# Another placing of the side work in an attention stage on five engines

## The chip, the cores and the metric

The kernel runs on one NeuronCore of a Trainium2 chip. The metric is the device time of one execution in microseconds (us). TensorE (PE in the profile) multiplies matrices and writes to PSUM; VectorE (DVE), ScalarE (ACT) and GpSimd (POOL) work on what it leaves there or in SBUF; SyncE (SP) issues the DMAs. Each engine takes its own instructions in program order and waits for the others by semaphores.

## The reference

16 sequences of 512 tokens with 128 features pass through half a mixture-of-experts layer, causal attention with 16 heads of 8 features and a linear bias on distance, and half a mixture-of-experts layer again, all in fp32.

```python
def reference(x, Wq, bq, Wk, bk, Wv, bv, Wo, bo, Wr, We):          # x: [16, 512, 128]
    x = x + 0.5 * ffn(layernorm(x), Wr, We)
    x = x + attn(layernorm(x), Wq, bq, Wk, bk, Wv, bv, Wo, bo)
    x = x + 0.5 * ffn(layernorm(x), Wr, We)
    return x

def attn(x, ...):                                                   # H = 16 heads of 8
    q, k, v = x @ Wq + bq, x @ Wk + bk, x @ Wv + bv
    scores = einsum('bthd,bshd->bhts', q, k) / sqrt(8) + slope[h] * -abs(s - t)
    scores = where(s > t, -inf, scores)
    out = einsum('bhts,bshd->bthd', softmax(scores), v)
    return out.reshape(Bb, Ss, Dd) @ Wo + bo

def ffn(x, Wr, We):                      # 8 experts, the best two per token, capacity 193
    top_vals, top_idx = top_k(einsum('btd,ed->bte', x, Wr), 2)
    ...
    return einsum('btk,btkd->btd', softmax(top_vals), gathered)
```

## The kernel before

`macaron` runs three stages one after the other: `moe_layer` ("moe1"), `attention`, `moe_layer` ("moe2"). Only `attention` matters here. It works in steps; `all_steps` (L760) runs b from -3 to 16, the middle ones in a loop. Step b does work for several sequences at once: it forms the attention of sequence b, finds the row maxima of sequence b + 1, projects and splits q and k of sequence b + 2, and normalises sequence b + 3.

A step has four groups g (four heads each), and a group has eleven units n = 0 to 10. All engines follow the same walk (`walk`, L773), so that each engine's own program order comes from three tables.

- **The two score streams.** In unit n, PE takes the bf16 scores for the maximum (L884 and L887, 512 columns in all, or 384 for n = 4 to 7) into a ring of three PSUM banks `att_max`, and DVE reduces them (`find_max`, L1093) into `att_neg_max`. In units 0 to 9, PE then takes the bf16 scores for the exponential (L906) into another ring of three, `att_exp`, and ACT exponentiates them into `att_probs` (L986). The scores of the maximum use 64 rows of PE's array and those of the exponential the other 64.
- **The ring.** PE may fill bank m % 3 when the reduction that used it last is over. There are 44 maximum units in a step, and m starts again at 0 in each; so unit 0 of a step waits for the last but one reduction of the step before (m = 42), unit 1 for the last one (m = 43), and unit 2 for an older one (m = 41). Everywhere else a unit waits for the reduction three units back.
- **PV.** POOL masks `att_probs` above the diagonal (L1058, after exponentials 3, 7 and 9 of a group: one, two and one instruction). The product with v (`weigh_values`, L922) of the group before is taken in four pieces j = 0 to 3 of 512, 384, 256 and 128 columns, in fp32 with four heads in the four column strips of the array. `PV_AFTER` says after which unit each piece comes. Piece 0 waits for all four masks of its group. After piece 3 of an odd group ACT copies the result to `att_oT` (`copy_values`, L997).
- **Side work.** One PSUM bank, `att_side`, serves ten kinds of work in turn: turning the normalised input (`turn_h`), `project_q`, `project_k`, `project_v`, the transposed maxima (`shift_lo`, `shift_hi`), turning the two halves of the result (`turn_o0`, `turn_o1`), `turn_o` and `output`. `SIDE_WORK[g]` says after which unit each comes. PE writes the bank and ACT or DVE reads it; PE may write again when it has been read. DVE reads `project_v` (L1127), `output` (L1135) and `turn_o0`/`turn_o1` (L1143, L1145), ACT the others. All are fp32 and use the whole array, but for the two shifts.
- **Splits.** `PREPARE` says after which unit POOL (DVE for the first k) splits q and k into three bf16 parts (`split_q0` to `split_q3`, L807, L810, L814, L817; k alike). SP stores the parts to DRAM and loads them, stacked, for the next steps.

At a unit's end `walk` calls the PV piece first and the side work second.

## Time and profile before

| what | us |
|---|---|
| median of 3 runs | 884.57 |
| lowest, highest | 882.65, 884.86 |
| the profiled execution: time, span of its instructions | 882.65, 880.9 |
| PE busy, of the span | 806.4 (92%) |
| DVE busy, of the span | 737.7 (84%) |
| ACT busy, of the span | 630.7 (72%) |
| POOL busy, of the span | 537.1 (61%) |
| granted TensorE clock, mean | 0.954 of full speed |

The attention stage lies between about 170 and 713 us. Its steps b = 0 to 14 have both score streams; they are read best one by one, since the stretches before and after them have other limits. A wait is charged in the profile to the instruction in front of which its engine sat idle. PE's busy time is that of pipelined matmuls whose ends are modelled, so that it needs a second look where it seems full.

### The profile page before, as it was taken

The page shows a single profiled execution, that of the slowest core. Times are in us where ns is not written, and L with a number is a line of the kernel's source. Part 1 is how long each engine was busy: PE and PEld are TensorE (multiplying, and loading weights), DVE is VectorE, ACT ScalarE, POOL GpSimd, SP SyncE. Part 2 cuts the span into 40 slices and gives each one's busy share as a digit, 9 for nine tenths or more (in the row PEclk, how much of TensorE's full clock was granted, in tenths as well). Part 3 has the DMA queues.
Part 4 walks back from the last instruction along what each step waited for, and adds up shares of the span by engine and source line. Part 5 has one row for each costly group of instructions (what it writes and reads, how often), then busy time and mean ns, then how long its engine had stood idle before and what let it go on. Part 6 is the DMA issues. An engine that isn't in the chain of part 4 may idle for free. (4 is left out here: it accounts for less than half of the span.)

```text
span 880.9 us, 23978 instructions
## 1 busy us (share of the span) xinstructions
PE 806.4 (92%) x6498; PEld 386.5 (44%) x6498; DVE 737.7 (84%) x2534; ACT 630.7 (72%) x1538; POOL 537.1 (61%) x838
## 2 busy tenths in 40 slices
PE   4999999539899999999999999999999967999997
PEld 3445444114344444444444444444444334454543
DVE  4899999349889999998998999999899226999996
ACT  3677777311688888888888888888878835777775
POOL 3688888432655764665575476466553323888887
PEclk9999999755899999999999999999999987999999
DMA  6600000043222332332242133233221000101011
GB/s 173 114 0 0 0 0 0 2 161 121 101 101 71 137 110 68 115 119 96 74 139 95 67 132 108 66 115 125 94 76 36 2 23 3 37 24 36 24 36 37
DMA packets 57044, 62.50 MB, mean 71 GB/s; under 512 B 6752, under 2 KB 50656, under 8 KB 56864
## 3 DMA queue, kind: packets, MB, share of 16 engines
q1 hardware_dynamic: 56992, 61.86, 21.7%
q8 instruction: 26, 0.43, 0.2%
q14 instruction: 26, 0.21, 0.1%
HBM read 32.23 MB, written 29.36 MB: 70 GB/s over the span
## 5 line engine op out<-in xcount | busy, mean ns | idle before, releaser
L1093 DVE TENSOR_REDUCE att_neg_max<-att_max 128x1 bf16<-128x512 f32 (+3 forms) x704 | 404.5, 635 | 42.1 <-PE att_max L887 41.9
L986 ACT ACTIVATE att_probs<-att_exp 128x512 f32<-128x512 f32 x640 | 340.9, 599 | 68.5 <-PE att_exp L906 66.8
L1058 POOL TENSOR_SCALAR_AFFINE_SELECT att_probs<-att_probs 128x512 f32<-128x512 f32 x256 | 157.1, 634 | 165.6 <-ACT att_probs L986 163.0
L906 PE MATMUL att_exp<-att_q_st,att_k_st 53*128 53x512 bf16 (+3 forms) x1024 | 207.5, 301 | 0.5 <-ACT att_probs L986 0.5
L884 PE MATMUL att_max<-att_k_st,att_q_st 51*128 51x384 bf16 (+2 forms) x768 | 182.5, 284 | 12.2 <-DVE att_neg_max L1093 6.8
L359 ACT ACTIVATE moe_scaled<-moe_hi,moe_gates 128x128 f32<-128x128 f32 x512 | 145.4, 369 | 67.2 <-PE moe_hi L306 64.2
L922 PE MATMUL att_pv<-att_probs,att_v 128*32 128x512 f32 (+3 forms) x2048 | 190.3, 444 | 2.1 <-POOL att_probs L1058 2.1
L519 DVE SCALAR_TENSOR_TENSOR x<-moe_lo,moe_gates,x 128x128 f32 (+1 forms) x512 | 160.4, 339 | 13.9 <-PE moe_lo L300 13.0
L887 PE MATMUL att_max<-att_k_st,att_q_st 64*128 64x128 bf16 x1024 | 166.5, 223 | 0.1
L884 PEld LDWEIGHTS att_max<-att_k_st,att_q_st 51*128 51x128 bf16 x768 | 71.5, 96 | 179.1 <-DVE att_neg_max L1093 137.3
L300 PE MATMUL moe_lo<-moe_we,moe_hT 128*128 128x512 f32 x256 | 136.2, 614 | 0.0
L306 PE MATMUL moe_hi<-moe_we,moe_hT 128*128 128x512 f32 x256 | 132.7, 600 | 0.0
L396 POOL TENSOR_TENSOR moe_part<-moe_scaled 128x256 f32<-128x256 f32 x128 | 94.1, 735 | 37.1 <-ACT moe_scaled L359 34.3
L887 PEld LDWEIGHTS att_max<-att_k_st,att_q_st 64*128 64x128 bf16 x1024 | 89.4, 97 | 0.7 <-DVE att_neg_max L1093 0.2
L306 PEld LDWEIGHTS moe_hi<-moe_we,moe_hT 128*128 128x128 f32 x256 | 49.5, 193 | 62.9 <-issue 59.3
L906 PEld LDWEIGHTS att_exp<-att_q_st,att_k_st 53*128 53x128 bf16 x1024 | 67.8, 94 | 11.7 <-ACT att_probs L986 8.8
L410 POOL TENSOR_TENSOR x<-x,moe_part 128x128 f32 (+1 forms) x128 | 58.6, 457 | 12.6 <-DVE x L519 12.5
L337 ACT ACTIVATE moe_hn<-x,moe_nmr,moe_rstd 128x128 f32 (+1 forms) x128 | 52.7, 493 | 16.6 <-DVE moe_nmr L453 16.5
L922 PEld LDWEIGHTS att_pv<-att_probs,att_v 128*32 128x32 f32 x2048 | 40.6, 108 | 49.3 <-issue 38.8
L300 PEld LDWEIGHTS moe_lo<-moe_we,moe_hT 128*128 128x128 f32 x256 | 44.7, 195 | 31.8 <-issue 23.0
L403 POOL TENSOR_TENSOR moe_part<-moe_part 128x128 f32<-128x128 f32 x128 | 58.2, 454 | 0.2
L389 POOL TENSOR_TENSOR moe_rstd<-moe_veps,f_consts 128x4 f32<-128x4 f32 x32 | 32.5, 1016 | 40.4 <-DVE moe_veps L448 36.9
(81 smaller groups left out, 864.6 us busy)
## 6 DMA issues: line engine op xcount, KB each, us to landing
qk_parts<-att_parts SPq DMA_DIRECT2D x32, 384.0 KB, 2.8
att_q_st<-qk_parts SPq DMA_DIRECT2D x64, 192.0 KB
att_k_st<-qk_parts SPq DMA_DIRECT2D x64, 192.0 KB
qk_parts<-att_parts SPq DMA_DIRECT2D x32, 256.0 KB, 2.3
x<-in_L_attn_x SPq DMA_DIRECT2D x16, 256.0 KB, 2.8
qk_parts<-att_parts SPq DMA_DIRECT2D x32, 128.0 KB, 1.7
out<-x SPq DMA_DIRECT2D x16, 256.0 KB, 2.3
moe_we<-in_L_ffn_We SPq DMA_DIRECT2D x2, 512.0 KB, 4.6
```

Source lines behind the costliest of these rows:

```text
L300: nc.tensor.matmul(lo_ps[t][:], hT[par][:, t * P:(t + 1) * P], we[:, 0:HE, :], start=True, stop=True).then_inc(lo_out, 1)
L306: nc.tensor.matmul(hi_ps[t % 2][:], hT[par][:, t * P:(t + 1) * P], we[:, HE:E, :], start=True, stop=True).then_inc(hi_out, 1)
L359: ins = nc.scalar.activation(scaled[t % 2][:, e, :], hi_ps[t % 2][:, e, :], ACT.Copy, scale=gates[par][:, t, HE + e:HE + e + 1])
L396: nc.gpsimd.tensor_tensor(part2[t % 2][:], scaled[t % 2][:, 0:2, :], scaled[t % 2][:, 2:4, :], ALU.add).then_inc(part_step, 1)
L519: nc.vector.scalar_tensor_tensor(out=xt(b, t), in0=lo_ps[t][:, e, :], scalar=gates[par][:, t, e:e + 1], in1=xt(b, t), op0=ALU.mult, op1=AL ...
L884: nc.tensor.matmul(max_ps[m % RING][:, at:at + width - P], q_st[par][low:low + FAR_ROW, r, i * P:(i + 1) * P], k_st[par][low:low + FAR_ROW ...
L887: mm = nc.tensor.matmul(max_ps[m % RING][:, at + width - P:at + width], q_st[par][low:low + SIDE, r, i * P:(i + 1) * P], k_st[par][low:low ...
L906: mm = nc.tensor.matmul(exp_ps[m % RING][:, c:c + S - j * P], k_st[par][low:low + FINE_ROW, r, j * P:(j + 1) * P], q_st[par][low:low + FIN ...
L922: mm = nc.tensor.matmul(pv_ps[VW * hh:VW * (hh + 1), j * P:S], v[par][:, j, 4 * half_at + hh, ab, :], probs[g % 2][:, n, c:c + S - j * P], ...
L986: nc.scalar.activation(probs[g % 2][:, n, :], exp_ps[m % RING][:], ACT.Exp).then_inc(exp_done, 1)
L1058: nc.gpsimd.affine_select(out=view, in_=view, compare_op=ALU.is_ge, fill=0.0, base=0, pattern=[[0, 4], [1, P]], channel_multiplier=-1).the ...
L1093: nc.vector.tensor_reduce(neg_max[par][:, g // 2, 1 - g % 2, heads[0]:heads[0] + len(heads), i], max_ps[m % RING][:, 0:len(heads) * width] ...
```

## The change

Nothing is added or removed; three tables and one call order in `walk` are changed. `SIDE_WORK` moves eight of the ten kinds of side work, most by one to three units, among them `project_k` from unit 10 to 8 of the first group and `project_v` from unit 3 of the third group to unit 6 of the second. `PREPARE` moves the splits of q by three units and those of k by one back. `PV_AFTER` moves pieces 2 and 3 one unit forward, from 8 and 10 to 7 and 9. In `walk` the side work now comes ahead of the PV piece of the same unit; no unit of the new tables has both.

```diff
 SIDE_WORK = [
-    {1: "project_q", 5: "shift_hi", 10: "project_k"},
-    {2: "turn_o1"},
-    {0: "turn_o", 3: "project_v", 6: "shift_lo", 10: "output"},
-    {2: "turn_o0", 5: "turn_h"},
+    {2: "project_q", 4: "shift_hi", 8: "project_k"},
+    {1: "turn_o1", 6: "project_v"},
+    {1: "turn_o", 6: "shift_lo", 10: "output"},
+    {1: "turn_o0", 8: "turn_h"},
 ]
...
-PREPARE = {(0, 2): "split_q0", (0, 3): "split_q1", (0, 4): "split_q2", (0, 5): "split_q3",
-           (1, 0): "split_k0", (1, 1): "split_k1", (1, 2): "split_k2", (1, 3): "split_k3", (2, 5): "add_bias"}
+PREPARE = {(0, 5): "split_q0", (0, 6): "split_q1", (0, 7): "split_q2", (0, 8): "split_q3",
+           (0, 10): "split_k0", (1, 0): "split_k1", (1, 1): "split_k2", (1, 2): "split_k3", (2, 5): "add_bias"}
...
-PV_AFTER = {3: 0, 5: 1, 8: 2, 10: 3}
+PV_AFTER = {3: 0, 5: 1, 7: 2, 9: 3}
...
+                    if on_side and n in SIDE_WORK[g] and present(b, SIDE_WORK[g][n]):
+                        on_side(b, par, half, SIDE_WORK[g][n])
                     if on_pv and n in PV_AFTER:
...
-                    if on_side and n in SIDE_WORK[g] and present(b, SIDE_WORK[g][n]):
-                        on_side(b, par, half, SIDE_WORK[g][n])
```

Three places of the loop's first step show what moves. The first is PE at the end of the first group, before the change. `att_max` with `L884` or `L887` is a maximum unit, `att_exp` an exponential unit, `att_pv` a PV piece, and `att_side` with `att_wk` is `project_k`.

```order
L875 REGISTER_ALU
L887 MATMUL att_max1<-att_k_st1,att_q_st1 128x128 x4
L922 MATMUL att_pv<-att_probs1,att_v1 32x128 x4
L931 REGISTER_ALU
L937 MATMUL att_side<-att_hT0,att_wk 128x512
L875 REGISTER_ALU
L884 MATMUL att_max2<-att_k_st1,att_q_st1 128x384
```

The same place after the change:

```order
L906 MATMUL att_exp2<-att_q_st0,att_k_st0 128x256 x2
L931 REGISTER_ALU
L937 MATMUL att_side<-att_hT0,att_wk 128x512
L875 REGISTER_ALU
L884 MATMUL att_max0<-att_k_st1,att_q_st1 128x128
L887 MATMUL att_max0<-att_k_st1,att_q_st1 128x128
L884 MATMUL att_max0<-att_k_st1,att_q_st1 128x128
L887 MATMUL att_max0<-att_k_st1,att_q_st1 128x128
L899 REGISTER_ALU
L906 MATMUL att_exp0<-att_q_st0,att_k_st0 128x256 x2
L922 MATMUL att_pv<-att_probs1,att_v1 32x128 x4
```

`project_k` stood behind the last unit and the last PV piece, and two more units and that piece now come behind it. The second place is DVE around the copy of v (L1127), which stands before the change in the third group, between units 3 and 4:

```order
L1116 TENSOR_SCALAR att_veps<-att_mean_var 128x4
L1091 REGISTER_ALU
L1093 TENSOR_REDUCE att_neg_max<-att_max 128x1
L1124 REGISTER_ALU
L1126 REGISTER_ALU
L1127 COPY att_v<-att_side 128x32x2x8
L1091 REGISTER_ALU
L1093 TENSOR_REDUCE att_neg_max<-att_max 128x1
```

After the change it stands in the second group, between unit 6 and unit 7:

```order
L1093 TENSOR_REDUCE att_neg_max<-att_max 128x1
L1124 REGISTER_ALU
L1126 REGISTER_ALU
L1127 COPY att_v<-att_side 128x32x2x8
L1091 REGISTER_ALU
L1093 TENSOR_REDUCE att_neg_max<-att_max 128x1
L1091 REGISTER_ALU
L1093 TENSOR_REDUCE att_neg_max<-att_max 128x2
```

The copy has left the statistics of the third group and now has one more reduction of 384 columns and then those of two heads each behind it. The third place is POOL in the first group, before the change; L1058 is a mask, the lines from L807 to L817 are the four splits of q:

```order
L807 TENSOR_SCALAR att_parts<-att_qk 128x512
L1050 ISA
L1058 AFFINE_SELECT att_probs<-att_probs 128x4x128
L809 REGISTER_ALU
L810 TENSOR_TENSOR att_rest<-att_qk,att_parts 128x512
L812 REGISTER_ALU
L814 TENSOR_SCALAR att_parts<-att_rest 128x512
L816 REGISTER_ALU
L817 TENSOR_TENSOR att_parts<-att_rest,att_parts 128x512
L1050 REGISTER_ALU
L1058 AFFINE_SELECT att_probs<-att_probs 128x4x128 x2
```

After the change:

```order
L810 TENSOR_TENSOR att_rest<-att_qk,att_parts 128x512
L1050 REGISTER_ALU
L1058 AFFINE_SELECT att_probs<-att_probs 128x4x128 x2
L812 REGISTER_ALU
L814 TENSOR_SCALAR att_parts<-att_rest 128x512
L816 REGISTER_ALU
L817 TENSOR_TENSOR att_parts<-att_rest,att_parts 128x512
L1050 REGISTER_ALU
L1058 AFFINE_SELECT att_probs<-att_probs 128x4x128
```

The two masks of unit 7 now stand between the second and the third split, and the last mask of the group waits in the queue behind the fourth.

## Rows read from the trace of the kernel before

**Rows 1.** Busy time per engine in one step: us (instructions), clock, DMA share, GB/s.

```profile
312.30:343.70 31.40, 30.64 (x344) 14.45 (x343) 28.74 (x60) 26.05 (x53) 18.98 (x26) 1.00 0.30 103
```

**Rows 2.** Waits, 230 to 680 us: waiter, releaser, us in total, times, longest.

```profile
PEld att_max L884 <- DVE att_neg_max L1093: 121.6, 250, 0.8
...
DVE att_neg_max L1093 <- PE att_max L887: 29.1, 68, 0.9
```

**Rows 3.** Timeline of DVE over one step: start, us, instruction, count [idle, releaser].

```profile
312.56 4.01 DVE L1093 TENSOR_REDUCE att_neg_max<-att_max 128x1 bf16<-128x384 f32 x7 [0.30 <-PE att_max L887]
317.33 1.29 DVE L1093 TENSOR_REDUCE att_neg_max<-att_max 128x1 bf16<-128x512 f32 x2 [0.75 <-PE att_max L887]
318.81 1.02 DVE L1093 TENSOR_REDUCE att_neg_max<-att_max 128x1 bf16<-128x384 f32 x2 [0.20 <-PE att_max L887]
320.18 2.82 DVE L1093 TENSOR_REDUCE att_neg_max<-att_max 128x1 bf16<-128x384 f32 x5 [0.34 <-PE att_max L887]
323.53 1.89 DVE L1093 TENSOR_REDUCE att_neg_max<-att_max 128x1 bf16<-128x512 f32 x3 [0.54 <-PE att_max L887]
...
334.05 0.67 DVE L1127 COPY att_v<-att_side 128x512 f32<-128x512 f32 x1
...
338.92 0.69 DVE L1135 TENSOR_TENSOR x<-att_side,x 128x512 f32 x1 [0.46 <-PE att_side L955]
...
343.96 2.22 DVE L1093 TENSOR_REDUCE att_neg_max<-att_max 128x1 bf16<-128x384 f32 x4 [0.30 <-PE att_max L887]
```

**Rows 4.** Timeline of PE, first group of the step, same columns.

```profile
314.84 0.33 PE L884 MATMUL att_max<-att_k_st,att_q_st 51*128 51x384 bf16 x1 [0.34 <-DVE att_neg_max L1093]
...
315.44 0.33 PE L884 MATMUL att_max<-att_k_st,att_q_st 51*128 51x384 bf16 x1
...
315.84 1.12 PE L937 MATMUL att_side<-att_hT,att_wq 128*128 128x512 f32 x2
316.90 0.33 PE L884 MATMUL att_max<-att_k_st,att_q_st 51*128 51x384 bf16 x1
...
317.13 0.32 PE L884 MATMUL att_max<-att_k_st,att_q_st 51*128 51x384 bf16 x1
...
317.44 1.07 PE L922 MATMUL att_pv<-att_probs,att_v 128*32 128x512 f32 x8
318.44 0.28 PE L884 MATMUL att_max<-att_k_st,att_q_st 51*128 51x256 bf16 x1
...
318.62 0.27 PE L884 MATMUL att_max<-att_k_st,att_q_st 51*128 51x256 bf16 x1
...
318.99 0.85 PE L922 MATMUL att_pv<-att_probs,att_v 128*32 128x384 f32 x8
...
320.57 0.64 PE L922 MATMUL att_pv<-att_probs,att_v 128*32 128x256 f32 x8
...
321.69 0.43 PE L922 MATMUL att_pv<-att_probs,att_v 128*32 128x128 f32 x8
322.05 1.13 PE L937 MATMUL att_side<-att_hT,att_wk 128*128 128x512 f32 x2
323.11 0.33 PE L884 MATMUL att_max<-att_k_st,att_q_st 51*128 51x384 bf16 x1
```

**Rows 5.** Timeline of ACT at the end of the first group.

```profile
322.26 0.60 ACT L997 ACTIVATE att_oT<-att_pv 128x512 f32<-128x512 f32 x1
```

**Rows 6.** Timeline of POOL over the q split and the masks behind it.

```profile
321.59 1.16 POOL L817 TENSOR_TENSOR att_parts<-att_rest,att_parts 128x512 bf16<-128x512 f32 x1
322.70 1.81 POOL L1058 TENSOR_SCALAR_AFFINE_SELECT att_probs<-att_probs 128x512 f32<-128x512 f32 x3
```

**Rows 7.** Timeline of PE in the second and third groups.

```profile
327.73 0.23 PE L884 MATMUL att_max<-att_k_st,att_q_st 51*128 51x128 bf16 x1
...
328.14 0.64 PE L922 MATMUL att_pv<-att_probs,att_v 128*32 128x256 f32 x8
...
332.51 1.16 PE L941 MATMUL att_side<-att_wv,att_hT 128*128 128x128 f32 x8
```

## The prediction

> **What bounds the kernel now.** The change touches only the attention stage, so I read one step of it, first how busy each engine is and then who waits for whom. Two DVE waits for the same thing in neighbouring steps, at 312.56 and 343.96 us, put a step at 31.40 us [rows 3]. In one such step PE is busy for 30.64 us, DVE for 28.74, ACT for 26.05 and POOL for 18.98, at full TensorE clock [rows 1]. PE looks full. Yet its weight loads for the maximum scores wait 121.6 us for DVE's reductions, 250 times, and DVE waits 29.1 us for PE's maximum scores, 68 times [rows 2]. So neither is the bound all the way: in some stretches PE waits for a free bank of the ring, in others DVE waits for a full one.
>
> The Trainium skill (Perfetto Trace Analysis, Identifying the Most-Contended Engine) says that matmul busy time is no good measure of how near PE is to its limit, and the waits of PE's weight loads bear that out here. By the busy time alone PE would be the bound in every stretch and the order of its work would change nothing; that is one of the rivals below.
>
> Where each is late shows in DVE's timeline. In the first group DVE waits 0.75, 0.20 and 0.34 us and then 0.54 us for the first unit of the second group. From there it has work without a gap that matters until `output` (0.46), and waits once more in the fourth group (0.30) behind `turn_h` [rows 3]. The first group is where PE is late: it begins at 315.44 us, when the last reduction of the step before has freed the bank for unit 1, and from there to unit 0 of the second group at 323.11 us PE goes from piece to piece [rows 4]. From 323.53 us DVE sets the pace. The path around a step is therefore: DVE's last reduction, PE's first group, then DVE's second, third and fourth groups. The work of PE in the first group and that of DVE behind it add up.
>
> **Prices.** All from PE's starts in the first group [rows 4]. A unit that another unit follows takes 0.23 us at 512 columns (316.90 to 317.13) and 0.18 at 384 (318.44 to 318.62). The last one ahead of a PV piece or side work takes longer: 0.31 (317.13 to 317.44) and 0.37 (318.62 to 318.99). Such a switch of the array costs 0.08 to 0.19 us. The PV pieces 0 and 3 take 1.00 and 0.36 us from start to start; for piece 1 I take 0.78 and for piece 2 0.57, its busy times of 0.85 and 0.64 less the same 0.07 of overlap that pieces 0 and 3 show. `project_q` and `project_k` take 1.06 each. A unit 8 alone between two others takes 0.41 (327.73 to 328.14) [rows 7]. A maximum unit is ready for DVE 0.42 us after PE starts it (323.11 to 323.53) [rows 3, 4]; a reduction of 512 columns takes DVE 0.60 from start to start (three in 1.89, less 0.08 of overlap), and one of 384 takes 0.47 (two of them and three of 512 in 2.82) [rows 3].
>
> The Trainium skill (TensorEngine Tiling (Array Packing), Key Properties) states that a change of the tiling mode, not of the tile alone, drains TensorE. That speaks against this change, which makes more such switches: bf16 units use half of the rows, PV a quarter of the columns, side work the whole array. The rows show 0.08 to 0.19 us for one; without that cost PE's share of the first term below would be gone and the sum smaller by some 6 us in all.
>
> **The first group.** It has five places where PE leaves the score streams now (after units 1, 3, 5, 8 and 10) and seven then (2, 3, 4, 5, 7, 8, 9). I follow PE from unit 1 at 315.44: unit 2 at 315.67, `project_q` 316.03 to 317.09, unit 3, PV piece 0 at 317.42 to 318.42, unit 4, the shift at 318.74 to 318.90, unit 5, piece 1 at 319.22 to 320.00, units 6 and 7 and piece 2 to 321.11, unit 8, `project_k` at 321.50 to 322.56, unit 9, piece 3 to 323.33, unit 10, and unit 0 of the next group at 323.53, which is 0.42 later than now. DVE does worse than that. Now unit 10 has long been reduced when `project_k` ends, and one unit is ready 0.42 us later. Then `project_k` holds up units 9 and 10 as well: DVE can take unit 10 only at 323.33 + 0.39 = 323.72, reduces it for 0.60, and comes to the second group at 324.32 instead of 323.53 [rows 3]. **The first term is +0.8 us a step.** Its bounds: 0 if the earlier unit 2 helps as much as the switches cost; +1.1 if every switch costs 0.19.
>
> **POOL and ACT beside it.** Now the q splits and masks end at 324.51 (322.70 and 1.81), and PV piece 0 of the second group starts some 0.4 us behind them [rows 6]. Then the two masks of unit 7 stand between the second and the third split and the last mask behind the fourth. With 1.16 us for a two-input split [rows 6], 0.6 for the others and for a mask, and the exponentials as late as above, POOL gets to the end of that mask at about 325.3. PE reaches that piece by another wait at about 325.5: `turn_o1`, one unit earlier than now, needs the copy `att_oT`, which now starts at 322.26 and lasts 0.60 [rows 5] and then comes behind `project_k`'s copy, to end at about 324.4. I count both at nothing of their own, since the late DVE covers them; if the mask were 0.5 us later it would cost about that. The splits of k end within 0.3 us of where they do; SP has its loads issued some 12 us ahead of the next step.
>
> **The second group.** `project_v` moves into it: 332.51 is its start now, 1.09 us on PE (its 1.16 less 0.07) and 0.60 on DVE, where the copy at 334.05 has no wait in front of it [rows 3, 7]. In the third group DVE is behind PE, because it also has the statistics there, and so nothing waits. In the second group PE is at unit 6 at about 327.8, starts `project_v` at 328.1 and ends it at 329.2; DVE has reduced unit 6 by 328.8 and waits some 0.5 us for the bank. Units 7 and 8, with PV piece 2 between, follow too late for it by another 0.15. The copy's own 0.60 only changes its place. **The second term is +0.65 us a step**, with bounds of +0.2 (the copy waits for nothing but 0.2 of switches) and +1.1 (the late mask of POOL adds up).
>
> **The third and fourth groups.** Taking `project_v` out of the third group does not shorten it beyond the copy: PE's unit 6 has to wait for the bank that DVE's unit 3 frees, and from there to the end of `output` the chain is as long as now, so that the 0.46 us in front of `output` stay or grow to 0.6. At best they go. In the fourth group `turn_h` leaves unit 5, where it stood beside a PV piece, and the 0.30 us behind it go; at unit 8, with PV pieces after 7 and 9, it makes DVE wait for units 9 and 10 for 0.3 to 0.5. `turn_o0` is one unit earlier and waits for `output`'s DVE instruction, under cover of two reductions. **Both together I take at 0**, between -0.76 and +0.4.
>
> **Sum.** 0.8 + 0.65 = 1.45 us a step. The steps b = 0 to 13 have all of it, 14 in number: +20.3 us. The step 14 lacks q and k, the steps behind it have no maxima, and those ahead are at half clock and wait for the splits; I take them at 0, within 2 us. The profiled execution took 882.65 us, so 903.0; the median lies 1.9 us above it, which gives 904.9, and I say **905 us**.
>
> **The rivals.** *Even filling wins.* The new tables never put a PV piece beside side work, so PE is away from the units for 1.09 us at most instead of 2.1 (piece 0 and `project_v`). DVE has up to three units in store, so that it may never run dry: then the 0.46 and the 0.30 go and the 0.54 of the second group too, 1.3 us a step, 18 us, to 866 us. For it speaks that four of the six waits stand right behind such pairs. Against it speaks that the banks are not full at the start of a step, where unit 1 waits for the last reduction, and that PE has no pause in the first group in which moved work could go. A partial gain, the 0.76 alone, gives 874. It decides itself at unit 0 of the second group: if DVE starts it earlier than now, this rival is right. *PE is the bound all the way.* If its 30.64 of 31.40 us were real work, the order would not matter and the time stay at 884.6; the 121.6 us of waits speak against it. *POOL is late.* The last mask delays PV piece 0 in each step, by 0.5 us beyond the sum: 912 us. It needs exponential 7 to be late by as much as `project_q` is moved, which is possible.
>
> **How the numbers follow.** My forecast of a slowing by the two terms has a chance of 0.70; POOL's lateness on top 0.08; no change 0.08; a gain 0.14. A measurement of this kernel can tell 0.3%, 2.7 us, from no change. So slower 0.78, same 0.08, faster 0.14. The lower bounds of the two terms with the third at 0 give +0.2 us a step, 887; the upper ones with the third +0.4 give far more than POOL's rival, but hardly all at once. The range is 886 to 912: it leaves out the gain and half of no change, and 0.02 above.
>
> **What would show it.** In the changed profile a step should be near 32.85 us. DVE should start the second group's unit 0 0.8 us later after unit 1's start on PE, with its largest wait in the first group in front of unit 9. The copy of v should wait some 0.5 us for PE. The wait in front of `output` should stay and that behind `turn_h` move to unit 9. POOL's last mask of the first group should end just ahead of PV piece 0. If DVE has no wait behind `project_k`, or the copy of v none, the term concerned is wrong; if the fourth group lacks its waits, the third is.

## The result and the profile after

| | before | after |
|---|---|---|
| median, us | 884.31 (4 runs) | 920.64 (4 runs) |
| ratio, 95% interval | | 1.0394 (1.0364 to 1.0425) |
| span of the profiled execution, us | 880.9 | 917.2 |
| one step, us | 31.40 | 33.70 |

The changed kernel is slower by 36.3 us. The forecast was a slowing to 905, so by 20.7, with a range up to 912. The direction and the two engines' parts in it were right, the size was not. The ratios, here and below, leave out executions in the chip's slower state, of which there were two, of 938 us each, in the run below with the splits undone. The page of the profile shows that no work was added: as many instructions on every engine, 2 to 23 us more of busy time by engine, and a smaller share.

```profile
PE 828.9 (90%) x6498; PEld 383.5 (42%) x6498; DVE 748.5 (82%) x2534; ACT 641.5 (70%) x1538; POOL 539.3 (59%) x838
```

In one step, by the view of busy time per engine that [rows 1] show of before:

```profile
323.50:357.30 33.80, 32.35 (x343) 14.41 (x342) 29.55 (x61) 26.80 (x52) 19.24 (x27) 1.00 0.28 96
```

This window is 0.10 us longer than a step. PE looks busy for 1.7 us more than before with as many units in it, and DVE for 0.8: a busy time that grows with the waits is no work. The clock is full in both. The waits of the same stretch as in [rows 2], here of after (waiter, releaser, us in total, times, longest):

```profile
PEld att_max L884 <- DVE att_neg_max L1093: 131.8, 269, 0.9
...
DVE att_neg_max L1093 <- PE att_max L887: 43.0, 108, 2.0
...
PEld att_side L961 <- ACT att_oT L997: 11.6, 20, 0.7
...
DVE att_v L1127 <- PE att_side L941: 9.2, 14, 0.7
```

DVE's wait for maximum scores went from 29.1 to 43.0 us, and the copy of v waited 9.2 us for `project_v` in 14 waits, where before it had waited 1.6 us in two, in steps 13 and 14. PE's `turn_o1` waits for the copy `att_oT`, as worked out.

A step of after in DVE's timeline answers to [rows 3] (start, us, instruction, count [idle, releaser]); unit 1 of its first group starts on PE at 323.76 us, where [rows 4] have 315.44, so 8.32 us are to be taken off to lay it on the step of before.

```profile
325.87 0.69 DVE L1093 TENSOR_REDUCE att_neg_max<-att_max 128x1 bf16<-128x512 f32 x1 [0.38 <-PE att_max L887]
327.14 1.05 DVE L1093 TENSOR_REDUCE att_neg_max<-att_max 128x1 bf16<-128x384 f32 x2 [0.57 <-PE att_max L887]
328.74 1.02 DVE L1093 TENSOR_REDUCE att_neg_max<-att_max 128x1 bf16<-128x384 f32 x2 [0.55 <-PE att_max L887]
329.92 0.69 DVE L1093 TENSOR_REDUCE att_neg_max<-att_max 128x2 bf16<-128x512 f32 x1 [0.15 <-PE att_max L887]
331.31 2.57 DVE L1093 TENSOR_REDUCE att_neg_max<-att_max 128x2 bf16<-128x512 f32 x4 [0.70 <-PE att_max L887]
...
334.52 2.86 DVE L1093 TENSOR_REDUCE att_neg_max<-att_max 128x1 bf16<-128x512 f32 x5
338.06 0.69 DVE L1127 COPY att_v<-att_side 128x512 f32<-128x512 f32 x1 [0.68 <-PE att_side L941]
```

The waits of the first group are now 0.38, 0.57 and 0.55 us, 0.15 for unit 8 and 0.70 for unit 9, behind `project_k`. The copy of v (L1127) waits 0.68 us; it had no wait in [rows 3]. The end of the same step, third and fourth groups:

```profile
346.98 1.89 DVE L1093 TENSOR_REDUCE att_neg_max<-att_max 128x2 bf16<-128x512 f32 x3 [0.33 <-PE att_max L887]
349.10 0.69 DVE L1135 TENSOR_TENSOR x<-att_side,x 128x512 f32 x1 [0.24 <-PE att_side L955]
...
351.63 3.32 DVE L1093 TENSOR_REDUCE att_neg_max<-att_max 128x1 bf16<-128x512 f32 x6
355.11 0.69 DVE L1093 TENSOR_REDUCE att_neg_max<-att_max 128x2 bf16<-128x512 f32 x1 [0.16 <-PE att_max L887]
356.03 2.57 DVE L1093 TENSOR_REDUCE att_neg_max<-att_max 128x2 bf16<-128x512 f32 x4 [0.23 <-PE att_max L887]
```

The wait in front of `output` (L1135) has halved to 0.24, but unit 8 of the third group now waits 0.33 ahead of it, and where the fourth group had one wait of 0.30 it has 0.16 for unit 8 and 0.23 for unit 9 in its place, after one of 0.09 that this view folds into the row of six.

PE in the first and second groups, which answers to [rows 4] and [rows 7]:

```profile
323.76 0.33 PE L884 MATMUL att_max<-att_k_st,att_q_st 51*128 51x384 bf16 x1 [0.21 <-DVE att_neg_max L1093]
...
324.39 1.13 PE L937 MATMUL att_side<-att_hT,att_wq 128*128 128x512 f32 x2
...
329.81 1.13 PE L937 MATMUL att_side<-att_hT,att_wk 128*128 128x512 f32 x2
330.87 0.23 PE L884 MATMUL att_max<-att_k_st,att_q_st 51*128 51x128 bf16 x1
...
331.58 0.33 PE L884 MATMUL att_max<-att_k_st,att_q_st 51*128 51x384 bf16 x1
...
332.69 0.66 PE L961 MATMUL att_side<-f_consts,att_oT 128*128 128x128 f32 x4 [0.16 <-ACT att_oT L997]
...
333.94 1.06 PE L922 MATMUL att_pv<-att_probs,att_v 128*32 128x512 f32 x8
...
336.77 1.16 PE L941 MATMUL att_side<-att_wv,att_hT 128*128 128x128 f32 x8
```

Less 8.32, `project_k` ends and unit 9 starts at 322.55 (the prediction had 322.56), and the next group's unit 0 starts at 323.26 (323.53). DVE starts that unit at 332.60, which is 324.28 (324.32). So the first group came as it was worked out, to 0.04 us at `project_k` and at DVE, and to 0.27 at PE in between. From PV piece 0 at 333.94, 325.62 on the old scale, it runs late.

Adding up DVE's starts of unit 0 in each group gives how long the groups take. This table is worked out from the DVE timelines of one steady step of each run, and all that follows rests on it. The copy of v, 0.60 us of DVE, stands in the third group before and in the second after; the last row but one takes it out of both.

| us | 1st group | 2nd | 3rd | 4th | step |
|---|---|---|---|---|---|
| before | 8.24 | 6.84 | 9.16 | 7.16 | 31.40 |
| after | 8.98 | 8.40 | 8.71 | 7.61 | 33.70 |
| difference | +0.74 | +1.56 | -0.45 | +0.45 | +2.30 |
| the same without the copy | +0.74 | +0.96 | +0.15 | +0.45 | +2.30 |
| recorded terms | +0.8 | +0.65 | 0 (both) | | +1.45 |

### The profile page after: what moved, and what is told of

Read it like the earlier page. It is cut to its first block and busy times, and to the rows that moved or that the text cites. A ratio compares the mean times of both kernels' runs of the same rounds, so it can differ in the third digit from the quotient of the medians.

```text
span 917.2 us, 23978 instructions
## 1 busy us (share of the span) xinstructions
PE 828.9 (90%) x6498; PEld 383.5 (42%) x6498; DVE 748.5 (82%) x2534; ACT 641.5 (70%) x1538; POOL 539.3 (59%) x838
## 5 line engine op out<-in xcount | busy, mean ns | idle before, releaser
L1093 DVE TENSOR_REDUCE att_neg_max<-att_max 128x1 bf16<-128x512 f32 (+3 forms) x704 | 414.1, 636 | 61.0 <-PE att_max L887 58.7
L986 ACT ACTIVATE att_probs<-att_exp 128x512 f32<-128x512 f32 x640 | 357.6, 596 | 100.7 <-PE att_exp L906 96.9
L1058 POOL TENSOR_SCALAR_AFFINE_SELECT att_probs<-att_probs 128x512 f32<-128x512 f32 x256 | 159.1, 635 | 239.2 <-ACT att_probs L986 239.1
L906 PE MATMUL att_exp<-att_q_st,att_k_st 53*128 53x512 bf16 (+3 forms) x1024 | 223.0, 302 | 0.6 <-ACT att_probs L986 0.6
L884 PE MATMUL att_max<-att_k_st,att_q_st 51*128 51x384 bf16 (+2 forms) x768 | 191.3, 285 | 19.3 <-DVE att_neg_max L1093 11.3
L922 PE MATMUL att_pv<-att_probs,att_v 128*32 128x512 f32 (+3 forms) x2048 | 191.3, 446 | 2.7 <-POOL att_probs L1058 2.4
L887 PE MATMUL att_max<-att_k_st,att_q_st 64*128 64x128 bf16 x1024 | 176.1, 224 | 0.0
L884 PEld LDWEIGHTS att_max<-att_k_st,att_q_st 51*128 51x128 bf16 x768 | 71.1, 95 | 215.9 <-DVE att_neg_max L1093 160.5
L887 PEld LDWEIGHTS att_max<-att_k_st,att_q_st 64*128 64x128 bf16 x1024 | 88.0, 97 | 12.1 <-issue 11.7
L906 PEld LDWEIGHTS att_exp<-att_q_st,att_k_st 53*128 53x128 bf16 x1024 | 65.2, 94 | 11.6 <-ACT att_probs L986 8.6
L922 PEld LDWEIGHTS att_pv<-att_probs,att_v 128*32 128x32 f32 x2048 | 40.9, 108 | 53.1 <-issue 42.4
```

Of the source, the lines that this page charges most:

```text
L884: nc.tensor.matmul(max_ps[m % RING][:, at:at + width - P], q_st[par][low:low + FAR_ROW, r, i * P:(i + 1) * P], k_st[par][low:low + FAR_ROW ...
L887: mm = nc.tensor.matmul(max_ps[m % RING][:, at + width - P:at + width], q_st[par][low:low + SIDE, r, i * P:(i + 1) * P], k_st[par][low:low ...
L906: mm = nc.tensor.matmul(exp_ps[m % RING][:, c:c + S - j * P], k_st[par][low:low + FINE_ROW, r, j * P:(j + 1) * P], q_st[par][low:low + FIN ...
L922: mm = nc.tensor.matmul(pv_ps[VW * hh:VW * (hh + 1), j * P:S], v[par][:, j, 4 * half_at + hh, ab, :], probs[g % 2][:, n, c:c + S - j * P], ...
L986: nc.scalar.activation(probs[g % 2][:, n, :], exp_ps[m % RING][:], ACT.Exp).then_inc(exp_done, 1)
L1058: nc.gpsimd.affine_select(out=view, in_=view, compare_op=ALU.is_ge, fill=0.0, base=0, pattern=[[0, 4], [1, P]], channel_multiplier=-1).the ...
```

## The experiments

Theory: the time of a step is a path, PE's first group behind DVE's last reduction, then DVE's other groups; each move costs where PE, away from the maximum units, lets DVE run dry, and these costs add. DVE has a unit in store when PE has written it and DVE has still to reduce it; it runs dry when it has none. Its rivals are that one move makes nearly all of the cost, that the moves only cost together, or that POOL or ACT is behind it. Steps are given from a profiled execution, since they repeat there to 0.05 us, and to 0.10 in three of the runs with one part undone; times are medians beside the kernel before on the same chip.

**One part of the change alone, in four runs.** The two PV pieces:

```diff
-PV_AFTER = {3: 0, 5: 1, 8: 2, 10: 3}
+PV_AFTER = {3: 0, 5: 1, 7: 2, 9: 3}
```

> Only PV_AFTER is changed, pieces 2 and 3 one unit forward, which parts piece 3 from project_k and output. Theory of the path (the time of a step is PE's first group plus DVE's other three): one switch more in the first group, +0.1 to +0.2 us in a step of 31.40, so 886 to 888 us. Rival, that the even spreading of PV is what costs (a switch more in every group and both engines held): +0.6 a step or more, 893 us. Rival of even filling: piece 3 no longer delays output, the 0.46 us ahead of it go, 878 us.

Measured: 890.8 us, ratio 1.0082 (1.0057 to 1.0107), and 31.97 us a step, +0.57. The groups are 8.36, 7.09, 9.11 and 7.41. So the moved pieces cost nearly what the rival said, and this is the first thing that the sum had not priced: DVE waits at unit 8 in all four groups. Only the first group's +0.12 is the switch that the theory had.

The side work of the first group:

```diff
-    {1: "project_q", 5: "shift_hi", 10: "project_k"},
+    {2: "project_q", 4: "shift_hi", 8: "project_k"},
```

> Only the side work of the first group is moved (project_q to 2, the shift to 4, project_k to 8); PV and splits stay. Theory of the path: units 9 and 10 now come behind project_k for DVE, +0.6 to +0.8 us a step, 894 to 896 us. Rival, that the cost comes only with the PV pieces spread as well: under +0.2 a step, 887 us. Rival, that moving v was most of it: the same, 887 us.

Measured: 889.59 us, 1.0077 (1.0041 to 1.0113), 31.92 to 31.97 us a step, +0.54. The first group takes 8.78, +0.54; the others are as before to 0.07. DVE's waits, to be laid beside the 0.75, 0.20, 0.34 and 0.54 of [rows 3]:

```profile
350.01 0.69 DVE L1093 TENSOR_REDUCE att_neg_max<-att_max 128x1 bf16<-128x512 f32 x1 [0.38 <-PE att_max L887]
351.28 1.05 DVE L1093 TENSOR_REDUCE att_neg_max<-att_max 128x1 bf16<-128x384 f32 x2 [0.57 <-PE att_max L887]
352.88 1.62 DVE L1093 TENSOR_REDUCE att_neg_max<-att_max 128x1 bf16<-128x384 f32 x3 [0.55 <-PE att_max L887]
355.33 3.08 DVE L1093 TENSOR_REDUCE att_neg_max<-att_max 128x2 bf16<-128x512 f32 x5 [0.83 <-PE att_max L887]
```

The wait behind `project_k` was 0.54 us ahead of the next group's unit 0 and is 0.83 ahead of unit 9, with two reductions still to come. The theory holds, a little under its lower bound of 0.6.

The projection of v:

```diff
-    {2: "turn_o1"},
-    {0: "turn_o", 3: "project_v", 6: "shift_lo", 10: "output"},
+    {2: "turn_o1", 6: "project_v"},
+    {0: "turn_o", 6: "shift_lo", 10: "output"},
```

> Only project_v is moved, to unit 6 of the second group. Theory of the path: DVE waits for it there, +0.7 to +1.0 us a step, 895 to 899 us; the copy of v shows a wait of about 0.5 us in the trace. Rival, that DVE has its units in store when it does not come late from the first group: the copy waits under 0.2 us and the step grows by 0.2 or less, 887 us.

Measured: 894.62 us, 1.0124 (1.0087 to 1.0162), 32.19 us a step, +0.79: the dearest single move. Less the copy the second group takes 0.77 more and the third 0.02.

```profile
359.93 0.42 DVE L1145 TENSOR_TENSOR att_o<-att_side,att_rden 128x256 f32<-128x256 f32 x1
360.27 2.14 DVE L1093 TENSOR_REDUCE att_neg_max<-att_max 128x1 bf16<-128x512 f32 x4
363.08 0.69 DVE L1127 COPY att_v<-att_side 128x512 f32<-128x512 f32 x1 [0.68 <-PE att_side L941]
```

The copy waits 0.68 us, as in the changed kernel, though DVE does not come late from the first group here. What was taken for 0.5 is 0.68 in both.

The late groups:

```diff
-    {0: "turn_o", 3: "project_v", 6: "shift_lo", 10: "output"},
-    {2: "turn_o0", 5: "turn_h"},
+    {1: "turn_o", 3: "project_v", 6: "shift_lo", 10: "output"},
+    {1: "turn_o0", 8: "turn_h"},
```

> Only turn_o (0 to 1), turn_o0 (2 to 1) and turn_h (5 to 8) are moved; turn_h then stands in one unit with PV piece 2. Theory of the path with the new term: +0.3 to +0.5 us a step from DVE's waits for units 9 and 10 of the fourth group, 889 to 892 us. Rival, my recorded term of nothing: within 2.7 us of 884.3. Rival, that the extra came from the interplay with the late first group: a gain of the 0.30 us behind turn_h, 880 us.

Measured: 888.32 us, 1.0033 (1.001 to 1.0056), 31.64 us a step, +0.24, a little less than expected and all of it in the fourth group (7.41 against 7.16). The 0.30 us behind `turn_h` fell to 0.09, and 0.36 came in front of unit 9:

```profile
377.03 2.48 DVE L1093 TENSOR_REDUCE att_neg_max<-att_max 128x2 bf16<-128x512 f32 x4 [0.36 <-PE att_max L887]
```

The recorded third term took these two against each other at nothing.

The four costs add up to 0.57 + 0.54 + 0.79 + 0.24 = 2.14 us of the 2.30. By groups they make +0.65, +1.06, -0.10 and +0.50, beside the +0.74, +0.96, +0.15 and +0.45 of the change. So the sum is nearer than its parts: the third group is off by 0.25 and the second by 0.10 the other way. Three things are in none of the four runs: the splits, which are undone below, `turn_o1` one unit earlier, which no run tries by itself, and the order of side work and PV piece in one unit.

**Which of the two PV pieces.** Piece 2 alone:

```diff
-PV_AFTER = {3: 0, 5: 1, 8: 2, 10: 3}
+PV_AFTER = {3: 0, 5: 1, 7: 2, 10: 3}
```

> The kernel before with PV piece 2 alone moved from unit 8 to unit 7; piece 3 stays at 10. With both pieces moved and nothing else, a step took 31.97 us instead of 31.40. New theory: pieces 1 and 2 now both fall into units 4 to 7, whose reductions take DVE only 0.47 us each instead of 0.60, so that it runs dry at unit 8 in every group (0.15 to 0.27 us there); this piece alone costs +0.35 to +0.5 us a step, 889 to 892 us. Rival: it is piece 3, which adds a switch in the first group and in the third, that costs; this one then costs under 0.15 a step, 886 us.

Measured: 891.6 us, 1.009 (1.0057 to 1.0122), 31.75 us a step, +0.35: +0.25 each in the second and the fourth group, nothing in the first, and -0.16 in the third, where the wait in front of `output` falls from 0.46 to 0.13. Its waits for unit 8 are there in all four groups:

```profile
353.36 1.89 DVE L1093 TENSOR_REDUCE att_neg_max<-att_max 128x2 bf16<-128x512 f32 x3 [0.15 <-PE att_max L887]
...
360.83 2.49 DVE L1093 TENSOR_REDUCE att_neg_max<-att_max 128x2 bf16<-128x512 f32 x4 [0.15 <-PE att_max L887]
...
369.02 1.89 DVE L1093 TENSOR_REDUCE att_neg_max<-att_max 128x2 bf16<-128x512 f32 x3 [0.27 <-PE att_max L887]
...
377.25 3.08 DVE L1093 TENSOR_REDUCE att_neg_max<-att_max 128x2 bf16<-128x512 f32 x5 [0.15 <-PE att_max L887]
```

Each row that starts with a reduction to `128x2` is unit 8, and 0.15, 0.15, 0.27 and 0.15 us stand in front. With piece 2 at unit 8, PE had that unit out before it went to the piece. A wait in sight is not yet a cost: in the first and the third group this one is taken back by smaller waits behind it. Whether it is the short reductions of units 4 to 7 that leave DVE without a unit there, as the expectation says, no run separates. Piece 3 alone:

```diff
-PV_AFTER = {3: 0, 5: 1, 8: 2, 10: 3}
+PV_AFTER = {3: 0, 5: 1, 8: 2, 9: 3}
```

> The kernel before with PV piece 3 alone moved from unit 10 to unit 9; piece 2 stays at 8. Both pieces together cost 0.57 us a step, piece 2 alone 0.35. If the two add: +0.2 us a step, from the additional switch in the first group, 887 us. If piece 3 costs only behind an early piece 2: 0 or a gain in front of output, 883 us.

Measured: 885.17 us, 1.0009 (0.9992 to 1.0026), 31.57 us a step, +0.17, of which 0.10 lie in the first group. The ratio can't tell it from no change, the step can. Nothing is gained in front of `output`, which waits 0.51.

**Whether the second group is short of units, or its reductions are.** The v projection among the long reductions:

```diff
-    {2: "turn_o1"},
-    {0: "turn_o", 3: "project_v", 6: "shift_lo", 10: "output"},
+    {2: "turn_o1", 9: "project_v"},
+    {0: "turn_o", 6: "shift_lo", 10: "output"},
```

> The kernel before with project_v at unit 9 of the second group, among reductions of 0.60 us, instead of unit 6, among those of 0.47. At unit 6 the copy waited 0.68 us and the step grew by 0.79. If the short reductions are the cause: the copy waits 0.3 us or less and the step grows by 0.3 to 0.5, 889 to 891 us. If PE has no unit in store anywhere in this group: 1.54 us from unit 9's start to the bank full, less 0.42 and 0.60 for the reduction, a wait of 0.5 us and +0.6 to +0.8 a step, 893 to 895 us.

Measured: 892.15 us, 1.0077 (1.0054 to 1.0099), 31.98 us a step, +0.58, and the copy waits 0.47 us:

```profile
359.16 1.89 DVE L1093 TENSOR_REDUCE att_neg_max<-att_max 128x1 bf16<-128x512 f32 x3 [0.54 <-PE att_max L887]
...
365.96 0.69 DVE L1127 COPY att_v<-att_side 128x512 f32<-128x512 f32 x1 [0.47 <-PE att_side L941]
```

The wait is that of the second account, and the growth lies just under its 0.6 and above the 0.5 of the first. It is the wait of a DVE without store: PE starts the unit, DVE can take it 0.4 us later and is done with it, while the bank of v fills only 1.5 us after the unit's start. A reduction of 0.60 instead of 0.47 covers 0.13 more; the wait and the step's growth both went down by 0.21, so that 0.08 stay open.

**One part undone in the changed kernel, in four runs.** If the costs add, each should come back.

```diff
-PV_AFTER = {3: 0, 5: 1, 7: 2, 9: 3}
+PV_AFTER = {3: 0, 5: 1, 8: 2, 10: 3}
```

> The changed kernel with PV_AFTER as before (8 and 10); project_k then stands in one unit with piece 2, output with piece 3, turn_h with piece 2. If the costs add up: -0.58 us a step of 33.70, 911 us. If spreading was needed by the other moves, so that they pile up: a gain under 0.2 a step or a loss, 918 us or more.

Measured: 905.0 us, 1.0239 (1.0194 to 1.0285) to the kernel before, and 32.77 us in most steps (up to 32.86), -0.93: more than the 0.57 that the pieces cost alone. The third group gives half of it (8.24 against 8.71). There this kernel is not the one before with other side work: its `walk` has the order of the changed kernel, so that in unit 10 `output` (L955) goes ahead of piece 3 (L922), as PE's timeline shows:

```profile
342.91 1.16 PE L955 MATMUL att_side<-att_wo,att_o_fm 128*128 128x128 f32 x8
344.00 0.43 PE L922 MATMUL att_pv<-att_probs,att_v 128*32 128x128 f32 x8
```

In the run with v alone, which has the same tables in this unit and the old order, piece 3 starts at 340.07 and `output` 0.36 us behind it, and the third group takes 8.59. In front of `output` DVE waits 0.49 us there and 0.13 here. So 0.35 of the 0.93 lie in the third group with the order as their likely cause, and without them the pieces give back 0.58. A run of the kernel before with the order alone changed would show it; there is none.

```diff
-    {1: "turn_o1", 6: "project_v"},
-    {1: "turn_o", 6: "shift_lo", 10: "output"},
+    {1: "turn_o1"},
+    {1: "turn_o", 3: "project_v", 6: "shift_lo", 10: "output"},
```

> The changed kernel with project_v back at unit 3 of the third group; turn_o stays at 1. Alone from the kernel before, v cost 0.79 us a step. If it adds up: -0.8 us a step of 33.70, 907 to 909 us. If it weighs more in the changed kernel, where PE and DVE both come late to the second group: -0.95 or more, 906 us or less. If it piles up in the third group beside the PV piece of the same unit: -0.4 or less, 914 us.

Measured: 910.89 us, 1.0305 (1.0279 to 1.0331), 33.06 us a step in most steps, -0.64: less than the 0.79 alone, between two expectations. In the second group v and PV piece 2 share a cost: with v gone unit 8 waits 0.15 us, and the stretch from unit 7 to unit 8 takes 0.70 us, where it takes 0.52 with v and 0.46 in the kernel before. In the third group `project_v` goes ahead of PV piece 0 here and went behind it before.

```diff
-    {2: "project_q", 4: "shift_hi", 8: "project_k"},
+    {1: "project_q", 5: "shift_hi", 10: "project_k"},
```

> The changed kernel with the first group's side work back at 1, 5 and 10. Alone these moves cost 0.52 us a step. If the terms add: -0.5 us of 33.70, 912 to 913 us. If DVE, later by as much, had covered part of what comes behind in the second group: -0.3 or less, 916 us. If the late first group also brought the new waits of the second group with it: -0.8 or more, 908 us.

Measured: 912.63 us, 1.0325 (1.0284 to 1.0366), 33.25 us a step, -0.45 against 0.54 alone. The first group gives back 0.63 (8.98 to 8.35) and the second takes 0.18 (8.40 to 8.58). The expectation would call that a cost that DVE's lateness had covered, but the trace has another: with `project_k` at unit 10 and `turn_o1` at unit 1 the two want the side bank close together, `turn_o1` (L961, at 331.40 us) waits 0.31 us for ACT's copy of k where it waited 0.16 for `att_oT`, and DVE then waits 0.28 us for unit 6 instead of 0.09.

```diff
-PREPARE = {(0, 5): "split_q0", (0, 6): "split_q1", (0, 7): "split_q2", (0, 8): "split_q3",
-           (0, 10): "split_k0", (1, 0): "split_k1", (1, 1): "split_k2", (1, 2): "split_k3", (2, 5): "add_bias"}
+PREPARE = {(0, 2): "split_q0", (0, 3): "split_q1", (0, 4): "split_q2", (0, 5): "split_q3",
+           (1, 0): "split_k0", (1, 1): "split_k1", (1, 2): "split_k2", (1, 3): "split_k3", (2, 5): "add_bias"}
```

> The changed kernel with the splits on POOL where they were (q after units 2 to 5, k after units 0 to 3 of the second group). The four moves taken alone sum to 0.57 + 0.52 + 0.79 + 0.24 = 2.12 us a step of the 2.30; 0.18 are open. Theory: they are POOL's late mask of the first group, behind which PV piece 0 of the second waits for some 0.15 us; with the old places the piece starts earlier and the step shrinks by 0.1 to 0.2 us, 918 us. Rival: the 0.18 come from the other moves acting together (DVE comes late to the second group and PE then waits for banks in front of unit 5): no change, 920 us.

Measured: 918.66 us, 1.0381 (1.036 to 1.0402), and 33.71 us a step: nothing. The profiled execution of this run took 937.86 us, with the clock at half for 47.8 us from 724.55 on, behind the steady steps, and is not used beyond those. In the changed kernel's POOL timeline the last mask of the first group runs from 333.05 to 333.69, 0.2 us ahead of PV piece 0 at 333.94, as forecast:

```profile
331.24 0.62 POOL L814 TENSOR_SCALAR att_parts<-att_rest 128x512 bf16<-128x512 f32 x1
331.95 1.16 POOL L817 TENSOR_TENSOR att_parts<-att_rest,att_parts 128x512 bf16<-128x512 f32 x1
333.05 0.64 POOL L1058 TENSOR_SCALAR_AFFINE_SELECT att_probs<-att_probs 128x512 f32<-128x512 f32 x1
```

and it covers nothing that ACT's `att_oT` does not, whose copy ends at 332.64, just before `turn_o1` at 332.69:

```profile
330.98 0.69 ACT L1010 ACTIVATE att_qk<-att_side,att_bk_col 128x512 f32<-128x512 f32 x1 [0.42 <-PE att_side L937]
331.56 0.59 ACT L986 ACTIVATE att_probs<-att_exp 128x512 f32<-128x512 f32 x1
332.04 0.60 ACT L997 ACTIVATE att_oT<-att_pv 128x512 f32<-128x512 f32 x1
```

Taking the mask away does not help, so POOL's lateness is off the path. That the copy `att_oT` is off it too is read and not tried: PE waits 0.16 us for it at `turn_o1`, but then 0.15 us for a bank at unit 5, so that an earlier `turn_o1` would only lengthen the second wait.

**The path itself.** If PE's first group waits for DVE's last reduction, letting it start behind the last but one should shorten every step. The ring of three banks has 44 units a step, so it must be irregular once; this moves the place:

```diff
+        SKIP = 24
+        def max_bank(m):
+            return (m + (m >= SKIP)) % RING
...
-                if m >= RING:
-                    pe.wait_ge(max_read, b * NM + (m - RING + 1))
+                earlier = [k for k in range(m) if max_bank(k) == max_bank(m)]
+                if earlier:
+                    pe.wait_ge(max_read, b * NM + (earlier[-1] + 1))
                 elif after(b, 0):
-                    last = max(k for k in range(NM) if k % RING == m % RING)
+                    last = max(k for k in range(NM) if max_bank(k) == max_bank(m))
...
-                        nc.tensor.matmul(max_ps[m % RING][:, at:at + width - P],
+                        nc.tensor.matmul(max_ps[max_bank(m)][:, at:at + width - P],
```

> The kernel before, with the irregular place of the ring of maximum banks moved from the start of a step (units 0 and 1, which wait for the reductions two units back) to units 2 and 3 of the third group. Theory of the path: PE's first group then starts behind the last reduction but one, 0.60 us sooner, as long as PE has slack at the new place: -0.4 to -0.6 us a step of 31.40, 875 to 878 us. Rival, that DVE's own work sets the step and PE's start does not matter: no change, 884.5 us. Rival, that the new place is as bad as the old: +0.1 a step or more.

Measured: 901.17 us, 1.0211 (1.016 to 1.0261), 32.19 us a step, +0.79. (The steady steps make some 10 us of the 17; in the profiled execution steps 0, 11 and 12 take 33.6 to 33.8 us each; in each of them the clock is at half for 3.4 us, and the copy of v waits 2.6 to 2.8.) Neither expectation as a whole, but the groups tell both halves: the first takes 7.83 instead of 8.24, -0.41, and the third 10.36 instead of 9.16. (In these kernels the lines from 700 on stand 6 further down.)

```profile
352.20 1.29 DVE L1099 TENSOR_REDUCE att_neg_max<-att_max 128x1 bf16<-128x512 f32 x2 [0.34 <-PE att_max L893]
...
370.04 0.69 DVE L1133 COPY att_v<-att_side 128x512 f32<-128x512 f32 x1 [1.21 <-PE att_side L947]
```

DVE's first wait fell from 0.75 to 0.34, and the copy of v, which had none, waits 1.21: unit 3 of that group, behind which PE is away for PV piece 0 and `project_v`, now waited for the reduction two units back. The same in the changed kernel:

> The changed kernel with the same move of the irregular place. Theory of the path: as much as in the kernel before, -0.4 to -0.6 us of 33.70 a step, 912 to 914 us. Rival, that the changed kernel is bound by something else (the late masks of POOL, the copy att_oT): no change, 920 us.

Measured: 930.5 us, 1.0528 (1.0485 to 1.0572), 34.17 us a step, +0.47: -0.23 in the first group (8.75) and +0.69 in the third (9.40). Both expectations missed. That the changed kernel has less to gain in the first group, since its unit 2 comes ahead of `project_q` anyway, is an argument and not tested.

One unit earlier (`SKIP = 23`), where unit 3 finds a free bank:

> The kernel before with the irregular place of the ring one unit earlier than in the first try, at units 1 and 2 of the third group. There unit 3, which has PV piece 0 and project_v behind it, finds a free bank at once, and DVE is busy with statistics. The first try took 0.41 us off the first group and gave 1.20 back in the third. Theory of the path: the 0.41 stay and the third group is as before (9.16 us), so 31.0 us a step and 878 to 879 us. Rival: any place costs what the start of a step costs, since the ring is then short of a bank once a step: 884 us or more.

Measured: 881.71 us, 0.9973 (0.9956 to 0.999), 31.05 us a step, -0.35. The first group keeps its 7.83 and the third takes 9.21.

```profile
346.55 1.29 DVE L1099 TENSOR_REDUCE att_neg_max<-att_max 128x1 bf16<-128x512 f32 x2 [0.34 <-PE att_max L893]
348.04 1.02 DVE L1099 TENSOR_REDUCE att_neg_max<-att_max 128x1 bf16<-128x384 f32 x2 [0.20 <-PE att_max L893]
349.40 2.82 DVE L1099 TENSOR_REDUCE att_neg_max<-att_max 128x1 bf16<-128x384 f32 x5 [0.34 <-PE att_max L893]
352.76 1.89 DVE L1099 TENSOR_REDUCE att_neg_max<-att_max 128x1 bf16<-128x512 f32 x3 [0.54 <-PE att_max L893]
```

PE's start in the first group is on the path. It was not moved by the expected 0.60 us: counted from DVE's start of unit 0, `project_q` starts on PE at 0.14 instead of 0.55 us, 0.41 earlier, and the group gives all of that back. And on top of that, two of the side works away from the PV pieces:

```diff
-    {0: "turn_o", 3: "project_v", 6: "shift_lo", 10: "output"},
-    {2: "turn_o0", 5: "turn_h"},
+    {0: "turn_o", 3: "project_v", 6: "shift_lo"},
+    {0: "output", 2: "turn_o0", 9: "turn_h"},
```

> The ring of the run beside this one, and of the side work output one unit later (unit 0 of the fourth group) and turn_h at unit 9 in place of 5, so that neither stands with a PV piece. Theory of the path: DVE's waits of 0.46 and 0.30 us lie on the path; about 0.3 and 0.2 of them go, on top of the 0.41: 30.5 us a step, 870 to 873 us. Rival: as with turn_h at unit 8, DVE runs dry behind it just the same: 31.0 us a step, 878 us.

Measured: 877.65 us, 0.9933 (0.9908 to 0.9959): 6.7 us below the kernel before. Its interval and that of the ring alone (0.9956 to 0.999) just touch. The step is 31.00 us, so that the ring gives nearly all of it in the steps.

```profile
366.66 0.69 DVE L1141 TENSOR_TENSOR x<-att_side,x 128x512 f32 x1 [0.22 <-PE att_side L961]
...
371.09 4.28 DVE L1099 TENSOR_REDUCE att_neg_max<-att_max 128x1 bf16<-128x384 f32 x7 [0.29 <-PE att_max L893]
```

`output` waits 0.22 instead of 0.49, but 0.29 us stay in front of unit 6 though `turn_h` has left, and `turn_o0` now waits 0.43 us for DVE's part of `output`, with the next units behind it on PE. The third and fourth groups together take 16.35 us, as without the two moves (16.37). The forecast of 0.5 us for them was wrong; the rival had it.

## Why the prediction was wrong, point by point

The error is 16 us of 36. By the groups of a steady step, times the 14 steps of the sum, the third and fourth groups make 8.4 of it and the second 4.3, the first takes 0.8 off, and what lies outside these steps, taken at nothing, adds 3.7.

- **What bounds the kernel**: right. PE's first group and DVE's other three form the path. The ring runs moved PE's start by 0.41 us and the step followed by 0.35; where PE left the units in the wrong place it grew by 1.2 us in one group.
- **PE's full look**: right. Busy time grew with the waits, and reordering alone made 2.30 us a step, so the rival "PE is the bound all the way" is out. The Trainium skill (Perfetto Trace Analysis, Identifying the Most-Contended Engine) says that the busy share of matmuls is not a good measure of how close TensorE is to its limit. The busy views agree: 30.64 us and 32.35 us for the same matmuls.
- **The first group, +0.8**: right, measured +0.74, with `project_k`, unit 9 and DVE's next group at the forecast moments to 0.04 us. Alone its side work makes 0.54 and the PV pieces 0.12. PV piece 3 moved alone adds one more place there where PE leaves the streams, and the group takes 0.10 us more, within the 0.08 to 0.19 of the prices. The Trainium skill (TensorEngine Tiling (Array Packing), Key Properties) states that a change of tiling mode drains TensorE; this run agrees with it in sign. The working took 0.32 to 0.36 us for single units that its own prices put at 0.31 to 0.41, and came out to 0.01 at the end of `project_k` all the same, in part by luck.
- **The second group, +0.65**: under-sized, measured +0.96. The copy's wait was put at 0.5 us with DVE behind PE by some tenths; it is 0.68 in the steady steps of every run with v at unit 6, since DVE has no unit in store there, and v alone makes 0.77 of the 0.96. The remark on units 7 and 8 was right in kind and its 0.15 too high: PV piece 2 at unit 7 makes 0.25 in this group by itself, but beside v only 0.06. A cost of 0.12 was not in the sum: DVE starts unit 6 at 4.22 us after the group's start instead of 4.10. `turn_o1` is one unit earlier, so DVE takes its two instructions (0.72 us) ahead of unit 2, and PE waits for that unit's bank ahead of unit 5, which starts 0.33 us behind unit 4 (334.93 to 335.26). With only the first group's side work moved, DVE comes 0.54 late from the first group and unit 5 follows unit 4 by 0.18, so that the lateness is not the cause.
- **The third and fourth groups, 0**: this is the step that failed most, measured +0.60 (0.15 and 0.45). A gain and a loss were set against each other, a term of nothing, without pricing what the moved PV piece does there. In the fourth group piece 2 at unit 7 makes +0.25 and `turn_h` at 8 another +0.25 where a balance was taken. In the third the 0.46 in front of `output` stayed as time, split in 0.33 at unit 8, behind piece 2, and 0.24 at `output`. The upper bound of +0.4 was too low as well.
- **POOL and ACT at nothing**: right for POOL in the steady steps, though not in step 0 (below), and nothing speaks against it for ACT; the mask ended at 325.37 on the old scale (forecast 325.3), the copy at 324.32 (324.4), and undoing the splits changed nothing.
- **The number of steps**: fourteen steps with +1.45 made 20.3. By DVE's starts of unit 0, the twelve steps b = 1 to 12 took 27.7 us more, step 13 1.7, step 0 3.1 and step -1 1.6, which began 1.1 earlier; from step 14 to the end of the attention stage it is 2.6 and behind that 0.6, which makes the 36.3. So the parts outside, taken at 0 within 2 us, made 3.7, and step 0 made 0.8 more than a steady step.
- **The range** reached to 912 because its top was taken from one rival's price and the upper bounds of the terms, though given, were said to be unlikely together. They did not come together: the first term came in under its 0.8 and the second within its bounds. With the third at its bound of +0.4 and the other two as measured a step would have grown by 2.1 us, which is 29 us in 14 steps and already above 912.

In step 0 something else comes in, which the steady steps do not have. PV piece 0 of the second group waits for POOL's mask, 0.62 us before and 0.98 after (PE's timelines, before and then after):

```profile
231.75 1.06 PE L922 MATMUL att_pv<-att_probs,att_v 128*32 128x512 f32 x8 [0.62 <-POOL att_probs L1058]
```

```profile
232.72 1.94 PE L922 MATMUL att_pv<-att_probs,att_v 128*32 128x512 f32 x8 [0.98 <-POOL att_probs L1058]
```

After, the TensorE clock fell from 2.4 to 1.2 GHz during that wait, at 232.48 us, and came back at 235.90; the piece took 1.94 us instead of 1.06. It had first come back from half at 225.66, against 226.08 before. The busy view of that step, before and then after (stretch, length, PE, weight loads, DVE, ACT and POOL in us, granted clock, DMA):

```profile
222.00:253.00 31.00, 28.29 (x294) 12.01 (x291) 27.01 (x58) 24.38 (x50) 18.45 (x26) 0.93 0.23 79
```

```profile
222.00:256.00 34.00, 30.26 (x294) 11.89 (x291) 27.29 (x57) 25.38 (x50) 18.47 (x25) 0.90 0.21 72
```

The mean granted clock is 0.93 of full speed before and 0.90 after. Nearly the whole of the 3.1 us lies in the second group (10.43 us instead of 7.35). The longer wait and the slower piece, 0.4 and 0.9 us, are more than enough for the 0.8; no run tries them by themselves.

## What to carry to other kernels

When two engines hand over through a ring and take turns at being late, work out for every place where the producer leaves the stream how much the consumer has in store there, in its own short and long items, and do it for each stage that the table applies to: one global entry (a PV piece one unit earlier) cost 0.35 us a step, which was +0.25 in two groups, nothing in one and -0.16 in another. Do not let a gain and a loss of unlike cause cancel in a sum; carry both. And look where a ring restarts: moving that place to where the producer has slack was worth more (0.35 us a step) than the two moves of side work that were tried on top of it (0.05).

## What the runs showed that had not been expected

- The same move of one irregular place in a ring by a single unit made the difference between +0.79 and -0.35 us a step (901.17 and 881.71 us).
- A wait can be independent of how late its engine comes: the copy of v waited 0.68 us in the steady steps of six kernels, which ran from 32.19 to 34.17 us.
- Two moves that took 0.27 us off the wait in front of `output` shortened the step by 0.05 (31.05 to 31.00), while the median fell by 4 us; the profiled executions differ there in how long the clock stayed at half speed around the steps, which was not followed further.
- Which of two works of one unit goes first can matter as much as the unit: `output` ahead of PV piece 3 instead of behind it goes with a third group shorter by 0.35 us (8.24 and 8.59). The change has this order in its `walk`, and its tables never use it.
